# Two-layer graph attention: f1 added by TensorE in bfloat16 parts, the ELU's exponential part split over ScalarE and GpSimd, and the ends reordered

**Profile.** One profiled execution on the slowest core, in us unless ns is written; L12 is line 12 of the kernel. 1 busy time (PEld: TensorE's weight loads), 2 busy tenths in 40 slices (PEclk: granted clock), 3 DMA queues, 4 the chain that ended last, 5 costly groups with the idle time before them and its releaser, 6 DMA issues.

```text
span 279.7 us, 6026 instructions
## 1 busy us (share of the span) xinstructions
PE 248.3 (89%) x1989; PEld 221.4 (79%) x1989; DVE 214.2 (77%) x609; ACT 218.6 (78%) x387; POOL 208.9 (75%) x336
## 2 busy tenths in 40 slices
PE   0627799999999999998889899999999999999991
PEld 0526799999999999998667788888888888888880
DVE  2746569999999999999957887887978878766431
ACT  2127689999999999999817998888888888888880
POOL 4487659999999998887771799788797987874110
PEclk9999599999999999999999999999999999999998
DMA  5999952555454544000000001111111001111121
GB/s 139 233 230 236 230 80 24 80 66 76 71 78 73 74 78 70 2 5 0 0 2 0 2 0 40 40 39 40 37 40 37 24 17 40 39 40 37 39 77 40
DMA packets 26529, 17.32 MB, mean 62 GB/s; under 512 B 1665, under 2 KB 26497, under 8 KB 26497
## 3 DMA queue, kind: packets, MB, share of 16 engines
q0 software_dynamic: 8448, 8.39, 20.1%
q1 hardware_dynamic: 17616, 8.46, 10.9%
q10 hardware_dynamic: 432, 0.07, 0.2%
HBM read 21.11 MB, written 4.19 MB: 90 GB/s over the span
## 4 chain that ended last, share of the span: by engine, by line
PE 53%; ACT 22%; DVE 11%; issue 7%; POOL 2%; DMA 1%; ACTq 0%; DVEq 0%; POOLq 0%
PE ps L711 21%; PE ps L696 16%; ACT prob L521 9%; ACT logit L505 7%; PE ps L679 5%; PE ps L671 4%; DVE hn L342 4%; PE ps L633 3%; PE ps L660 3%; ACT arg L513 2%; PE ps L649 2%; ACT hT L528 2%; DVE stats L299 1%; DMA rows<-in_x_dram 1%; POOL rstd L204 1%
## 5 line engine op out<-in xcount | busy, mean ns | idle before, releaser
L216 POOL TENSOR_SCALAR xn<-rows,less_mean,rstd 128x128 f32<-128x128 f32 x116 | 67.2, 591 | 0.2
L711 PE MATMUL ps<-h,prob 128*128 128x128 f32 x512 | 60.0, 275 | 1.6 <-ACT prob L558 1.0
L383 DVE TENSOR_TENSOR logit<-ps,logit 128x1024 f32<-128x1024 f32 x32 | 39.1, 1224 | 28.6 <-ACT logit L551 28.6
L671 PE MATMUL ps<-hn,prob 128*128 128x128 f32 x512 | 60.8, 277 | 0.0
L696 PE MATMUL ps<-h_parts,ah_parts 128*128 128x512 f32 x192 | 60.1, 421 | 0.2 <-DVE hn L342 0.2
L711 PEld LDWEIGHTS ps<-h,prob 128*128 128x128 f32 x512 | 58.4, 192 | 1.9 <-issue 1.9
L671 PEld LDWEIGHTS ps<-hn,prob 128*128 128x128 f32 x512 | 59.1, 194 | 0.4 <-issue 0.4
L551 ACT ACTIVATE logit<-ps 128x1024 f32<-128x1024 f32 x32 | 32.7, 1024 | 23.1 <-PE ps L679 23.1
L505 ACT ACTIVATE logit<-ps,f_cols 128x512 f32<-128x512 f32 x64 | 41.0, 692 | 10.6 <-PE ps L660 10.5
L347 DVE CUSTOM_DVE_ANT_0 logit<-ps,logit 128x512 f32<-128x512 f32 x64 | 42.4, 679 | 7.7 <-ACT logit L505 7.6
L521 ACT ACTIVATE prob<-logit,neg_top 128x512 f32<-128x512 f32 x64 | 45.1, 736 | 1.6 <-DVE neg_top L347 1.6
(11 more groups left out here) (55 smaller groups left out, 340.8 us busy)
## 6 DMA issues: line engine op xcount, KB each, us to landing
codes<-in_adj_dram POOLq DMA_DIRECT2D x16, 512.0 KB, 5.9
rows<-in_x_dram SPq DMA_DIRECT2D x16, 256.0 KB, 7.0
out_dram<-res SPq DMA_DIRECT2D x16, 256.0 KB, 2.2
W_ext<-in_L_gnn_W_dram ACTq DMA_DIRECT2D x1, 64.0 KB, 2.6
gate<-in_L_gnn_a_dram SPq DMA_DIRECT2D x4, 0.5 KB, 6.1
bias_rows<-in_L_gnn_bias_dram SPq DMA_DIRECT2D x1, 64.0 KB, 6.3
a_cols<-in_L_gnn_a_dram ACTq DMA_DIRECT2D x2, 0.5 KB, 3.8
```

The lines of the kernel that those rows point to most:

```text
L216: last = nc.gpsimd.tensor_scalar(xn[:, q, c, :], rows[:, n % B, c, :], less_mean[:, q, c:c + 1], rstd[:, q, c:c + 1], ALU.add, ALU.mult)
L383: nc.vector.tensor_tensor(logit[:, two, :], ps[:, two, :], logit[:, two, :], ALU.add).then_inc(leaky1, 1)
L671: last = nc.tensor.matmul(psO[:, ci * D:(ci + 1) * D], prob[:, b % 2, c, ci * P:(ci + 1) * P], hn[:, c, :], start=(c == ci == 0), stop=(c ...
L711: last = nc.tensor.matmul(out1(b)[:, ci * D:(ci + 1) * D], prob[:, b % 2, c, ci * P:(ci + 1) * P], h2[:, b % 4, c, :], start=(c == ci == 0 ...
```

**Old kernel.**

- median of 3 runs: 280.18 us (279.85 to 282.5)
- profiled execution, its own time: 281.49 us
- span of its trace: 279.7 us
- PE busy: 248.3 us (89%)
- DVE busy: 214.2 us (77%)
- ACT busy: 218.6 us (78%)
- POOL busy: 208.9 us (75%)

**Reference program.**

```python
h = jnp.maximum(_layernorm(x), 0.0)
# layer 0
g = h @ W
f1, f2 = g @ a[:128, 0], g @ a[128:, 0]
e = leaky_relu(f1[:, :, None] + f2[:, None, :], negative_slope=0.2)
attention = softmax(where(adj > 0, e, NEG_BIG), axis=1)
x = x + elu(attention @ g)
# layer 1
h = jnp.maximum(_layernorm(x), 0.0)
alpha = where(adj == k, leaky(einsum('bid,bjd->bij', h * a_k, h)), neg_inf)   # k = 1..4
x = x + sigmoid(alpha) @ h + bias
```

**Modification.** f1 is no longer added to the penalty before the transposes. Its float32 value is split into three parts: the upper halves of f1, of f1 less its upper half, and of what then remains are read as bfloat16. PE turns these columns into 16 rows with one small product, DVE copies them to SBUF, and for each 128 x 128 block PE makes two bfloat16 products into the same PSUM block: the penalty against the identity, and a 0/1 matrix `pick` that sums the parts of the block's f1. ACT bounds the layer's output with relu(-o) and takes exp(-relu(-o)) of that; POOL adds it to the rows. The start, the step between the layers and the end have another order of work on all engines.

```diff
+        f_cols = sb("f_cols", [P, 2, 4, C])
+        f_rows = sb("f_rows", [4 * C, 2, P], BF16)
-        arg = sb("arg", [P, 2, C, N])
+            def make_pick():      # POOL, once
+                for i, k in enumerate((0, 2, 3)):
...
+                    nc.gpsimd.affine_select(out=picks[:, :], in_=picks[:, :], compare_op=ALU.not_equal, fill=1.0,
+                                            base=-k * C, pattern=[[-1, C]], channel_multiplier=1).then_inc(pick_sb, 1)
...
-            def arguments(b):     # POOL
...
-                for c in range(C - 1):
-                    last = nc.gpsimd.tensor_scalar(arg[:, q, c, :], pen[:, q, c, :], f_cols[:, q, c, 0:1], 1.0,
-                                                   ALU.add, ALU.mult)
+            def remainders(b):    # POOL
+                pool.wait_ge(f_sb, b + 1)
+                nc.gpsimd.tensor_tensor(f_cols[:, b % 2, 2, :], f_cols[:, b % 2, 0, :], upper(b % 2, 0),
+                                        ALU.subtract).then_inc(r1_sb, 1)
+                pool.wait_ge(r1_sb, b + 1)
+                nc.gpsimd.tensor_tensor(f_cols[:, b % 2, 3, :], f_cols[:, b % 2, 2, :], upper(b % 2, 2),
+                                        ALU.subtract).then_inc(r2_sb, 1)
+            def add_exp(b):       # POOL, before on DVE
+                pool.wait_ge(elu_sum, b + 1)
+                pool.wait_ge(elu_exp, b + 1)
+                nc.gpsimd.tensor_tensor(flat(rows[:, b, :, :]), oexp[:, :], flat(rows[:, b, :, :]),
+                                        ALU.add).then_inc(rows0, 1)
...
+            def feature_rows(b):  # DVE
+                dve.wait_ge(fT_ps, b + 1)
+                if b >= 2:
+                    dve.wait_ge(s_ps, C * (b - 1))
+                nc.vector.tensor_copy(f_rows[:, b % 2, :], f_rows_ps(b)).then_inc(fT_sb, 1)
...
             def add_relu(b):      # DVE
-                dve.wait_ge(elu_exp, b + 1)
+                dve.wait_ge(o_neg, b + 1)
-            def add_exp(b):       # DVE
-                dve.wait_ge(elu_sum, b + 1)
-                nc.vector.scalar_tensor_tensor(flat(rows[:, b, :, :]), oexp[:, :], 1.0, flat(rows[:, b, :, :]),
-                                               ALU.min, ALU.add).then_inc(rows0, 1)
...
-            def last_sum(b):      # ACT
...
-                nc.scalar.activation(arg[:, b % 2, C - 1, :], pen[:, b % 2, C - 1, :], ACT.Identity,
-                                     bias=f_cols[:, b % 2, C - 1, 0:1]).then_inc(arg3_sb, 1)
             def outputs(b):       # ACT
                 act.wait_ge(o_ps0, b + 1)
+                act.wait_ge(elu_exp, b)
+                nc.scalar.activation(o_less[:, :], psO, ACT.Relu, scale=-1.0).then_inc(o_neg, 1)
+            def output_exps(b):
+                act.wait_ge(o_neg, b + 1)
                 act.wait_ge(rows0, b)
-                nc.scalar.activation(oexp[:, :], psO, ACT.Exp).then_inc(elu_exp, 1)
+                nc.scalar.activation(oexp[:, :], o_less[:, :], ACT.Exp, scale=-1.0).then_inc(elu_exp, 1)
...
+            def feature_rows(b):  # PE
+                pe.wait_ge(r2_sb, b + 1)
+                nc.tensor.matmul(f_rows_ps(b), uppers(b % 2), ident_bf[:, :], start=True, stop=True,
+                                 skip_group_check=True).then_inc(fT_ps, 1)
             def arguments(b, c):  # PE
                 if c == 0:
-                    pe.wait_ge(arg_sb, b + 1)
-                    pe.wait_ge(arg3_sb, b + 1)
+                    pe.wait_ge(pen0, b + 1)
+                    pe.wait_ge(fT_sb, b + 1)
...
-                    last = nc.tensor.transpose(ps[:, c % 2, ci * P:(ci + 1) * P], arg[:, b % 2, ci, c * P:(c + 1) * P],
-                                               ident[:, :])
+                    at = ps[:, c % 2, ci * P:(ci + 1) * P]
+                    nc.tensor.matmul(at, pen[:, b % 2, ci, c * P:(c + 1) * P], ident_bf[:, :], start=ci == 0, stop=False,
+                                     skip_group_check=True)
+                    last = nc.tensor.matmul(at, pick[:, ci, :], f_rows[:, b % 2, :], start=False, stop=ci == C - 1,
+                                            skip_group_check=True)
```

The order on PE and DVE in a step (PE's part whole, DVE's cut to the first layer; POOL and ACT are reordered likewise, and the first adjacency load is issued before POOL's constants are made):

```diff
             rows_to_columns(0)
+            features(0)
+            feature_rows(0)
+            pe.wait_ge(pick_sb, 4)
             for s in range(-1, 2 * B + 1):
                 t, u = s, s - B
                 if has(t):
                     arguments(t, 0)
                     arguments(t, 1)
-                if has(t + 1):
+                if has(t + 1) and t >= 0:
                     features(t + 1)
-                if s + 2 < 2 * B and s <= B:
+                if s < B:
                     rows_to_columns(s + 2)
                 if has(t):
                     arguments(t, 2)
                     arguments(t, 3)
+                if s == B:
+                    rows_to_columns(s + 2)
                 if has(u):
                     products(u, 0)
-                if has(t - 1):
-                    weigh(t - 1, 0)
-                    weigh(t - 1, 1)
-                if has(u):
                     products(u, 1)
                 if has(t - 1):
-                    weigh(t - 1, 2)
-                    weigh(t - 1, 3)
-                if s + 2 < 2 * B and s > B:
+                    for c in range(C - 1):
+                        weigh(t - 1, c)
+                if has(t + 1) and t >= 0:
+                    feature_rows(t + 1)
+                if has(t - 1):
+                    weigh(t - 1, C - 1)
+                if B < s < 2 * B - 2:
                     rows_to_columns(s + 2)
                 if has(u - 1):
                     weigh1(u - 1)
```

```diff
                 if has(t):            # DVE, first layer
                     leaky(t, 0)
                     leaky(t, 1)
-                if has(t + 1):
-                    features(t + 1)
...
                 if has(t - 2):
                     add_relu(t - 2)
+                if has(t + 1) and t >= 0:
+                    features(t + 1)
...
-                    moments(n)
-                    merge(n)
-                if has(t):
-                    leaky(t, 2)
-                if has(t - 2) and t < B:
-                    add_exp(t - 2)
-                if has(t):
-                    leaky(t, 3)
...
+                            moments(n)
...
+                if has(t):
+                    leaky(t, 2)
+                    leaky(t, 3)
+                if s < B:
+                    merge(s + 4)
+                if has(t + 1) and t >= 0:
+                    feature_rows(t + 1)
...
+                if has(t):
+                    scale_h(t)
...
+                if 0 <= s < B - 1:
+                    penalty(s + 2)
```

More of the change, by code:

```diff
@@ L26, in build @@
     WIDE = D + 2
+    SLOT = WIDE + 2
     RING = 4
@@ L58, in build @@
         minus_one = sb("minus_one", [P, 1])
+        picks = sb("picks", [4 * C, C], BF16)
+        pick = sb("pick", [4 * C, C, P], BF16)
         minus_half = sb("minus_half", [P, C])
@@ L78, in build @@
         hn = sb("hn", [P, C, D])
+        o_less = sb("o_less", [P, N])
         oexp = sb("oexp", [P, N])
@@ L94, in build, with h_bank, f_rows_ps, halves @@
         psO_rows = psO.rearrange("p (c d) -> p c d", c=C)
+        def h_bank(b):
+            return 2 + 2 * (b % 2)
         def h_wide(b):
-            first = 2 + 2 * (b % 2)
-            return ps[:, first:first + 2, :].rearrange("p k (c e) -> p (k c) e", c=2)
+            first = h_bank(b)
+            return ps[:, first:first + 2, 0:2 * SLOT].rearrange("p k (c e) -> p k c e", c=2)
         def totals(b):
-            return h_wide(b)[:, :, WIDE:WIDE + 1].rearrange("p c o -> p (c o)")
+            return h_wide(b)[:, :, :, WIDE:WIDE + 1]
+        def f_rows_ps(b):
+            return ps[0:4 * C, h_bank(b), 2 * SLOT:2 * SLOT + P]
+        def halves(t):
+            return t.rearrange("p (k c) d -> p k c d", k=2)
+        def upper(q, k):
+            return f_cols[:, q, k, :].bitcast(BF16)[:, 1::2]
+        def uppers(q):
+            return f_cols[:, q, :, :].rearrange("p k c -> p (k c)").bitcast(BF16)[:, 1::2]
         def out1(b):
             return ps[:, (4, O_BANK)[b % 2], :]
+        def due(s, ahead):
+            return range(s + ahead + (s > B), min(s + ahead + (s >= B), 2 * B - 1) + 1)
         def flat(t):
             return t.rearrange("p c d -> p (c d)")
-        weights_in, params_in, consts, WT_ps, WT_sb, wa_ps, wide_sb, bias_sb, warmed = sems(
-            "weights_in params_in consts WT_ps WT_sb wa_ps wide_sb bias_sb warmed")
+        weights_in, params_in, consts, WT_ps, WT_sb, wa_ps, wide_sb, bias_sb, pick_sb, warmed = sems(
+            "weights_in params_in consts WT_ps WT_sb wa_ps wide_sb bias_sb pick_sb warmed")
         x_in = [sem(f"x_in{q}") for q in range(RING)]
@@ L147, in _ @@
                 if b >= RING:
+                    sp.wait_ge(mv, b - RING + 1)
                     sp.wait_ge(x_in[b % RING], 16 * (b // RING))
@@ L178, in _, with load_adj @@
         def _(pool):
+            def load_adj(b):
```

(151 more changed lines are left out.)

32 lines of the change are left out of this document (13 added, 19 removed).

**After the run.** The kernel now needs 20.3% more time.

The kernel became slower by a fifth. The median of its 4 runs is 341.45 us (336.52 to 343.39), beside 281.34 us for the kernel before. The ratio is 1.203 with a 95% interval of 1.186 to 1.219; it is taken over the undisturbed runs alone, the medians over all. The profiled execution took 336.52 us, its span is 334.8 us, and the mean granted clock was 0.97.

The account below looks back on a forecast made before the run. The prediction took PE to bound the middle of both layers. Its gains, 0.5 (products) + 1.5 (hn wait) + 1 (start) + 1 (between layers) = 4 us, took 280.2 to about 276.2 us, range 271.5 to 281.

Parts of the forecast that it names:

- That PE bounds the first layer: Middle of the first layer: PE sets the pace, busy 61.71 of 64 us, with DVE, ACT and POOL at 58 to 60.
- The price of the new products: First layer on PE: 512 weight loads at 57 ns, with 16 more, come to 29.9 us.
- The gain over the transposes: First layer on PE: bfloat16 products replace transposes whose weight loads took 31.2 us, saving only 1.3 us.
- Changes between float32 and bfloat16: First layer on PE: switching types takes some of the 1.3 us saved on weight loads, leaving 0.5 us.
- The wait for hn: First layer: PE waited 5.0 us in 13 pieces for hn from DVE; 1.5 us expected back.
- The start: Start of kernel: PE waited once, 5.6 us, for POOL sums; a chain of tiny steps saves about 1 us.
- Between the layers: Step between layers: PE was idle for 2.9 of 24 us; the new order should return about 1 us.
- The rival that was named: First layer: f1's chain and POOL's late add cost PE 0.3 us a batch, 284 us; slower by over 1%: 0.12.

**Why the prediction was wrong.**

The main cause is that the change puts a product with 16 rows and one with 128 rows by turns on PE, 32 products a batch, and that at each turn the next weight load does not overlap the product before. Each such step takes 0.159 us, where products of 128 rows follow one another at 0.055 us. With the 16 rows padded to 128 by zeros, and nothing else changed, the kernel took 288.65 instead of 341.45 us: 18 of the 20 per cent were this. With 96 rows it took 285.87 us, with 64 rows 334.05 us, and with the 16 rows kept but four products of a kind in a run 292.11 us.

- **That PE bounds the first layer** was right: it was busy 61.71 of 64 us before and all of 64 us after. It is also why the loss was paid in full.
- **The price of the new products** is the step that failed. The prediction took 0.057 us from the second layer's rows and counted 512 products and 16 more at 29.9 us, a gain of 1.3 us over the transposes. In that layer four products of 128 x 128 follow one another. Here each is followed by one with 16 rows, and 512 x 0.159 us are 81 us. The term was mis-sized by 52 us. The shape in the rows (128 partitions there) and the shape in the diff (4 * C = 16 partitions) differed, and the prediction carried the price across. The durations of the loads give no warning: 97 ns after, 98 ns in the second layer. Only busy time over count shows the overlap (24.8 against 14.4 us for 256).
- **The gain over the transposes** would not have come with full products either: eight float32 transposes took 0.87 us, and the 16 bfloat16 products in their place take 0.89 us at 0.055 us each.
- **Changes between float32 and bfloat16** were put at 0.8 us in all, from no row. The change of type alone costs nothing here: behind four bfloat16 products of the second layer the next float32 product starts after 0.06 us, the step of the bfloat16 products themselves (four start at 143.38 us, the float32 one at 143.61 us, in the kernel before). But in the kernel padded to 128 rows the float32 product behind a run of 16 starts 0.25 us after the last of them, 0.2 us too late; its weight load is idle for 0.17 to 0.20 us with "issue" as the reason. For two such runs in each of 16 batches that is 6 us. Whether the length of the run makes it, or the waits for other engines that stand at these places, was not tried.
- **The wait for hn** (g scaled for the attention product), 5.0 us before, of which 1.5 us was to come back: it did go. The changed kernel shows no such wait of PE in the first layer, and the kernel padded to 128 rows 1.1 us. In the latter the gain is 0.19 us a batch, and the small product that turns f1's parts into rows spent it twice over: with its 16 weight columns it makes the attention product, in which it stands, 3.99 instead of 3.58 us.
- **The start** was to give about 1 us, and this was too little. PE's one wait of 5.6 us for POOL's sums is gone; the first waits of the changed kernel that answer to it are 1.8, 1.0 and 0.8 us. With the rows padded to 128, the fourth features product (h @ W) starts 4.4 us earlier than before, part of it by the clock (1.00 against 0.95 from 32 to 64 us). In the changed kernel the slow products hide it: its second and third features products come at 19.4 and 31.2 us, where they came at 20.9 and 29.7 us.
- **Between the layers** about 1 us was to come back, and about 3 us were lost. The prediction read the gain from the idle time in one window of 24 us; such a window still shows 2.4 us idle against 2.9 us. But from the second layer's first product with the arguments to its last the changed kernel takes 125.9 us, where it took 123.0 us, with PE waiting 1.9 us for normalised rows from POOL. POOL's add of the exponential, 1.28 us, stands right before these rows, there and in the kernel padded to 128 rows, which has the same wait.
- **The rival that was named**, that the long chain of f1 and the late add on POOL make PE wait 0.3 us a batch, did not come in the changed kernel: PE waits for nothing from 32 to 190 us. The add has its price where the slow steps do not cover it: in the passage just told, and in the 7.6 us of a batch (below). The slower ending came by another way than the one that was priced.
- **The clock.** The changed kernel ran some stretches at a lower granted clock, 0.83 on average from 66 to 76 us and 0.69 from 181 to 192 us, which are parts at 1.2 GHz in place of 2.4, after PE had been busy without a gap since 32 us. Two batches took 12.16 instead of 10.53 us. The kernel before had 1.00 throughout from 64 to 250 us. By an estimate from these rows (2 x 1.63 us, and 0.31 of 11 us) about 7 us of the loss are this, and the wide spread of its runs fits it; which cause it has was not tried.

With the rows padded to 128, a loss of 2.4% is left, 3.8 us between the spans. A batch takes 7.59 us there against 7.14 us, but the faster start gives most of that back: the last features product starts only 1.2 us later than before. The larger part, 3.3 us, lies in the second and third steps of the second layer, where PE waits for POOL. Two more runs went for the batch. With the turning product padded to 128 weight columns the kernel took 289.7 us, with it left out 286.82 us (2.1% over before), and a batch stayed at 7.6 us both times, because PE then waits for DVE's passes, and among these the penalty pass grows by as long as it overlaps POOL's add. What putting the add back on DVE, or the old order at the passage, would give stays open.

**What to carry to other kernels.**

Take the price of a product from a row in which its neighbours have the shape they will have in your kernel: a product of 16 rows is not cheaper than one of 128, and by turns with products of 128 rows each costs three times as much. If a short contraction has to stand among full ones, pad it with zeros to more than 64 rows (96 did here), or collect the short ones in a run. Compare busy time over count with the mean of one: where they are equal, nothing overlaps. To find a small loss that is left, compare the starts of the same product along the whole span, and not one steady batch times their number.

**What was not expected of the hardware.**

- Padding a product from 16 to 128 rows, eight times the data, made its step fall from 0.159 to 0.055 us. 96 rows do as well as 128 (0.06 us), 64 as badly as 16 (0.16 us).
- The same holds for weight columns: the product of 16 columns between float32 products steps at 0.15 us, of 128 columns at 0.06 us. The float32 products before it gained too, 2.75 against 2.84 us for 24.
- Going from bfloat16 to float32 is free behind four products (0.06 us), but behind a run of 16 it is 0.25 us (83.06 to 83.31 us with 128 rows). The cause is open.
- A penalty pass on DVE (128 x 2048 bfloat16) is longer by as much as it overlaps POOL's add of two 128 x 512 float32 tiles: 0.75, 0.98, 1.09 and 1.27 us for 0.20, 0.43, 0.54 and 0.72 us of overlap. This is read from three traces; no run varied it alone.
